# A fused transformer layer on eight cores: fillers, queues and weight loads of the early slots moved, and exponents of the drain taken two banks at a time

**Profile.** How to read it: one execution, slowest core, us unless ns; L and a number is a source line. 1 busy time by engine, 2 the same in 40 slices (tenths; PEclk the granted TensorE clock), 3 DMA queues, 4 the chain that set the end, 5 groups by cost and what they waited for, 6 DMA issues and landing times.

```text
span 192.7 us, 3403 instructions; the slowest of 8 cores (183.1 to 192.7 us)
## 1 busy us (share of the span) xinstructions
PE 176.5 (92%) x1291; PEld 100.6 (52%) x1291; DVE 128.2 (67%) x288; ACT 106.1 (55%) x201; POOL 34.1 (18%) x49
## 2 busy tenths in 40 slices
PE   7788779898399989998999989999999999999991
PEld 2333435432122334433444433445999999898891
DVE  1867876677166799999998993327629966423442
ACT  0425332766256799999789799822443625452320
POOL 8037932735003900000000000000000000000000
PEclk9999965555555699999999999859999999999999
DMA  3724132769310201100000000000000000100001
GB/s 96 177 55 82 41 108 62 150 160 301 101 44 5 82 3 53 32 7 0 5 3 5 0 7 1 3 0 0 2 3 0 0 3 0 54 0 3 0 2 54
DMA packets 8083, 8.22 MB, mean 43 GB/s; under 512 B 1721, under 2 KB 6017, under 8 KB 7938
## 3 DMA queue, kind: packets, MB, share of 16 engines
q1 hardware_dynamic: 7696, 7.40, 14.8%
q10 hardware_dynamic: 370, 0.60, 1.3%
HBM read 3.67 MB, written 0.52 MB: 22 GB/s over the span
## 4 chain that ended last, share of the span: by engine, by line
PE 65%; SPq 14%; DMA 7%; DVE 4%; POOL 4%; ACT 2%; issue 2%; DVEq 0%; POOLq 0%
PE PS L650 17%; PE PS L763 15%; PE PS L632 14%; SPq L365 11%; PE PS L673 5%; PE PS L675 4%; PE PS L674 4%; DMA probs<-in_consts 4%; PE PS L516 3%; DVE rowmax L947 3%; DMA x_in<-in_x 2%; ACT probs L835 1%; PE PS L511 1%; POOL const_rows L464 1%; SPq L377 1%
## 5 line engine op out<-in xcount | busy, mean ns | idle before, releaser
L947 DVE TENSOR_REDUCE rowmax<-PS 128x2 f32<-128x1024 f32 x64 | 75.3, 1220 | 18.4 <-PE PS L617 18.1
L835 ACT ACTIVATE probs<-PS 128x512 f32<-128x512 f32 x128 | 67.7, 595 | 19.7 <-PE PS L632 18.8
L650 PE MATMUL PS<-probs,V 128*32 128x256 f32 x512 | 47.8, 452 | 1.7 <-ACT full L843 1.7
L632 PE MATMUL PS<-Qst,Kst 32*128 32x512 f32 x128 | 41.8, 575 | 4.6 <-DMA Qst<-nm_lo 3.5
L617 PE MATMUL PS<-Kst,Qst 32*128 32x512 f32 x128 | 37.7, 590 | 1.7 <-DMA Qst<-whole_lo 0.7
L632 PEld LDWEIGHTS PS<-Qst,Kst 32*128 32x128 f32 x128 | 17.5, 210 | 33.3 <-ACT probs L835 14.2
L895 ACT ACTIVATE probs<-PS,b 128x512 f32<-128x512 f32 x28 | 19.2, 688 | 21.3 <-PE PS L675 20.7
L1019 DVE SCALAR_TENSOR_TENSOR x_in<-PS,weight,x_in 128x128 f32<-128x128 f32 x56 | 15.8, 344 | 20.2 <-PE PS L763 20.1
L763 PEld LDWEIGHTS PS<-w,probs 128*128 128x128 f32 x224 | 26.8, 192 | 1.0
L763 PE MATMUL PS<-w,probs 128*128 128x128 f32 x224 | 27.0, 275 | 0.0
L650 PEld LDWEIGHTS PS<-probs,V 128*32 128x32 f32 x512 | 11.0, 116 | 20.8 <-ACT probs L835 11.1
(11 more groups left out here) (104 smaller groups left out, 144.7 us busy)
## 6 DMA issues: line engine op xcount, KB each, us to landing
w<-in_w SPq DMA_DIRECT2D x1, 1024.0 KB, 10.0
Kst<-whole_hi SPq DMA_DIRECT2D x14, 64.0 KB, 2.1
Qst<-whole_hi SPq DMA_DIRECT2D x14, 64.0 KB, 2.1
x_in<-in_x SPq DMA_DIRECT2D x2, 256.0 KB, 5.1
probs<-in_consts ACTq DMA_DIRECT2D x1, 512.0 KB, 7.8
out<-x_in SPq DMA_DIRECT2D x2, 256.0 KB, 2.3
Kst<-whole_lo SPq DMA_DIRECT2D x7, 64.0 KB, 2.1
Qst<-whole_lo SPq DMA_DIRECT2D x7, 64.0 KB, 2.1
```

Of the source, the lines that this page charges most:

```text
L632: pe.matmul(st_bank(J * w + i), Kst[b][rows, g, q * P:(q + 1) * P], Qst[b][rows, g, :], start=True, stop=True).then_inc(st_ready, 1)
L650: last = pe.matmul(ctx_bank[32 * j:32 * j + 32, queries], values[:, at:at + 32], probs[:, w % PROBS_RING, j, queries], start=first, stop=l ...
L835: act.activation(probs[:, w % PROBS_RING, B_HEADS[i], :], st_bank(n), ACT.Exp)\
L947: dve.reduce_max(rowmax[k % 2][:, 2 * p:2 * p + 2, q], PS[:, 2 * p:2 * p + 2, :], AX_X).then_inc(max_taken, 1)
```

**Starting point.**

| | us |
|---|---|
| median of 3 runs | 196.36 (195.36 to 197.42) |
| the profiled execution's own time | 194.51 |
| its span on the slowest core (core 3) | 192.7 |
| spans of cores 0 to 7 | 187.4, 183.7, 183.2, 192.7, 186.6, 183.1, 188.4, 183.4 |
| granted TensorE clock of cores 0 to 7, share of full | 0.914, 0.923, 0.931, 0.875, 0.914, 0.959, 0.916, 0.933 |

**Reference program.**

```
xn = layernorm(x)                                    # x: 16 x 512 x 128, f32
Q, K, V = lora_linear(xn) as 16 heads of 8           # W, bias, rank-8 LoRA
s = Q K^T / sqrt(8) + slope_h * (key - query)        # ALiBi
x = x + xn + rezero * lora_linear(softmax(s) V)
xf = layernorm(x)
p = softmax(xf @ gate_w + gate_b); keep the top 2 of 8 experts
x = x + sum_e w_e * (relu(xf @ w1_e + b1_e) @ w2_e + b2_e)
```

**Modification.** Both expert weight arrays are issued on SyncE's queue ahead of the constants, before any stacking. SyncE no longer stacks group 2: ScalarE's queue does, in slot 2. The parts that are rounded (`whole_hi`) go out on `hi_ready`, without waiting for the remainders. Fillers sit on other sides of the early slots; sides 11 to 14 get two matmuls each on constant data, whose result nobody reads. The second sequence is normalised by ScalarE, not GpSimd, and V's copy has a buffer of its own. In the drain two ScalarE instructions of 1024 columns replace four of 512 in a step.

```diff
--- before.py
+++ after.py
@@ -88,7 +88,7 @@
 
 def small_in_slot(t):
 
-    names = {-1: ["xn0"], 1: ["v0"], 2: ["xn1"], 5: ["v1"], 25: ["ctx0_0"], 26: ["ctx0_1"], 27: ["attn0"],
+    names = {-1: ["xn0"], 1: ["v0"], 2: ["xn1"], 4: ["v1"], 25: ["ctx0_0"], 26: ["ctx0_1"], 27: ["attn0"],
              29: ["out0"], 35: ["x2_0"], 36: ["gate0"]}.get(t, [])
     if t >= QT and t % QT == 0 and t // QT <= STEPS // QT:
         names = [f"max{t // QT - 1}"] + names
@@ -108,8 +108,10 @@
     return SMALL.index(name)
 
 
-V_IN_SLOT = (1, 5)
-WHOLE_IN_SLOT = {0: 1, 3: 2, 4: 3}
+V_FROM_SIDE = (2, 9)
+XN1_SIDE = 4
+WHOLE_FROM_SIDE = {1: 0, 2: 5, 3: 7}
+WARM_SIDES = {11: 2, 12: 2, 13: 2, 14: 2}
 
 
 def ring_tiles():
@@ -199,6 +201,8 @@
         stats = sb("stats", [P, B * QT, 6])
         mv = sb("mv", [P, B * QT, 2])
         nr = sb("nr", [P, 4, B * QT])
+        shift = sb("shift", [P, QT])
+        v_in = sb("v_in", [P, B, S])
         full = sb("full", [P, 4, S])
         lo_rows_hi = sb("lo_rows_hi", [P, 2, S], F32R)
         Qst = [sb(f"Qst{b}", [P, G, S], F32R) for b in range(B)]
@@ -282,7 +286,7 @@
         stored = sem("stored")
 
         def v_copy(b):
-            return full[:, b, :]
+            return v_in[:, b, :]
 
         def whole_bank(m):
             return PS[:, (CTX_BANK, RING_BANKS[0], RING_BANKS[1], CTX_BANK)[m], :]
@@ -324,6 +328,21 @@
         def st_bank(n):
 
             return PS[:, DRAIN_BANKS[n % J] if in_drain(n) else ring_bank(n), :]
+
+        def place_group(eng, k):
+
+            b, g = k // G, k % G
+            heads = slice(PART_ROWS * g, PART_ROWS * (g + 1))
+            for i, (stack, his, lo) in enumerate(((Kst[b], (0, 2), 1), (Qst[b], (0, 1), 2))):
+                m = 2 * b + i
+
+                eng.wait_ge(hi_ready, m + 1)
+                for n in his:
+                    eng.dma_start(stack[n:P:KINDS, g, :].bitcast(F32), whole_hi[heads, m, :].bitcast(F32))\
+                       .then_inc((k_placed, q_placed)[i][k], 16)
+                eng.wait_ge(parts_ready[b], i + 1)
+                eng.dma_start(stack[lo:P:KINDS, g, :].bitcast(F32), whole_lo[heads, m, :].bitcast(F32))\
+                   .then_inc((k_placed, q_placed)[i][k], 16)
 
         block = ctx.enter_context(nc.Block())
 
@@ -350,23 +369,12 @@
             sp.dma_start(gate_b[:, :], d["gate_b"].broadcast_to([P, E])).then_inc(gate_in, 16)
             sp.dma_start(b1[:, :], d["b1T"]).then_inc(b_in, 16)
             sp.dma_start(b2[:, :], d["b2"]).then_inc(b_in, 16)
+            sp.dma_start(w1[:, :, :], d["w1"].rearrange("e c h -> c e h")).then_inc(w1_in, 16)
+            sp.dma_start(w2[:, :, :], d["w2"].rearrange("e (k p) c -> p (e k) c", p=P)).then_inc(w2_in, 16)
             sp.wait_ge(consts_ready, 1)
             place_consts(0)
 
-            def place_group(k):
-
-                b, g = k // G, k % G
-                heads = slice(PART_ROWS * g, PART_ROWS * (g + 1))
-                for i, (stack, parts) in enumerate(((Kst[b], (whole_hi, whole_lo, whole_hi)), (Qst[b], (whole_hi, whole_hi, whole_lo)))):
-                    m = 2 * b + i
-
-                    sp.wait_ge(parts_ready[b], i + 1)
-                    for n, part in enumerate(parts):
-                        sp.dma_start(stack[n:P:KINDS, g, :].bitcast(F32), part[heads, m, :].bitcast(F32))\
-                          .then_inc((k_placed, q_placed)[i][k], 16)
-
-            for k in range(1, G - 1):
-                place_group(k)
+            place_group(sp, 1)
 
             for k in range(STEPS // QT):
                 b, g, m = k // G, k % G, k % 2
@@ -377,12 +385,10 @@
                     sp.dma_start(Qst[b][row:P:HEAD_ROWS, g, :].bitcast(F32), part[:, :].bitcast(F32))\
                       .then_inc(negmax_placed[m], 16)
                 if k == 0:
-                    place_group(G - 1)
+                    place_group(sp, G - 1)
                     place_consts(1)
-                    sp.dma_start(w1[:, :, :], d["w1"].rearrange("e c h -> c e h")).then_inc(w1_in, 16)
-                    sp.dma_start(w2[:, :, :], d["w2"].rearrange("e (k p) c -> p (e k) c", p=P)).then_inc(w2_in, 16)
                 if k + G < GROUPS:
-                    place_group(k + G)
+                    place_group(sp, k + G)
 
             for b in range(B):
 
@@ -431,7 +437,7 @@
                 pool.tensor_tensor(whole_lo[:, m, :], full[:, m, :], whole_hi[:, m, :].bitcast(F32), ALU.subtract)\
                     .then_inc(parts_ready[m // 2], 1)
 
-            def normalise_x1():
+            def scales_of_x1():
 
                 var, y, a, c = (nr[:, i, QT:] for i in range(4))
                 pool.wait_ge(x1_seed, 2)
@@ -441,10 +447,8 @@
                     link(pool.tensor_tensor(a, a, var, ALU.mult))
                     link(pool.tensor_scalar(a, a, -0.5, 1.5, ALU.mult, ALU.add))
                     link(pool.tensor_tensor(y, y, a, ALU.mult))
-                link(pool.tensor_scalar(c, mv[:, QT:, 0], -1.0, None, ALU.mult))
-                for q in range(QT):
-                    last = pool.tensor_scalar(xn[1][:, q, :], x_in[1][:, q, :], c[:, q:q + 1], y[:, q:q + 1], ALU.add, ALU.mult)
-                last.then_inc(x1_normalised, 1)
+                link(pool.tensor_tensor(c, mv[:, QT:, 0], y, ALU.mult))
+                link(pool.tensor_scalar(shift[:, :], c, -1.0, None, ALU.mult))
 
             def scale_by_rezero():
                 pool.wait_ge(rest_in, 16 * 3)
@@ -462,7 +466,7 @@
             pool.wait_ge(v_clear, 2 * B)
             pool.wait_ge(consts_in, 16)
             pool.tensor_copy(const_rows[:, :], consts).then_inc(consts_ready, 1)
-            normalise_x1()
+            scales_of_x1()
             split_lo(0)
             split_lo(1)
             place_v(0)
@@ -697,18 +701,22 @@
                 project_first(n)
             project_whole(0)
 
-            def fill_side(t, side):
-
-                if t in WHOLE_IN_SLOT:
-                    project_whole(WHOLE_IN_SLOT[t], side)
-                for b, at in enumerate(V_IN_SLOT):
-                    if t == at and side == 0:
+            def fill_side(n):
+
+                for m, first in WHOLE_FROM_SIDE.items():
+                    if n - first in (0, 1):
+                        project_whole(m, n - first)
+                for b, first in enumerate(V_FROM_SIDE):
+                    if n == first:
                         fill(f"v{b}")
                         v_half(b, 0)
-                    if t == at and side == 1:
+                    if n == first + 1:
                         pass_small(f"v{b}")
-                if t == 2 and side == 0:
+                if n == XN1_SIDE:
                     pass_small("xn1")
+                if n in WARM_SIDES:
+                    pe.wait_ge(hi_ready, WHOLE)
+                    keep_warm(WARM_SIDES[n], CTX_BANK)
 
             for t in range(SLOTS):
                 w = t - LAG
@@ -732,8 +740,7 @@
                         weigh(unit // 2, unit % 2)
                     if side == 0 and names and names[0].startswith("max"):
                         pass_small(names.pop(0))
-                    if t < LAG:
-                        fill_side(t, side)
+                    fill_side(2 * t + side)
                     if t == STEPS + LAG and side == 0:
                         hidden(EARLY_IN_SLOT[t])
                 if t >= LAG:
@@ -814,7 +821,6 @@
             def copy_v(b):
                 act.wait_ge(small_filled, small_before(f"v{b}") + 1)
 
-                act.wait_ge(parts_ready[0], b + 1)
                 act.activation(v_copy(b), small_of(f"v{b}"), ACT.Copy).then_inc(small_emptied, 1)
 
             def negate_max(k):
@@ -834,6 +840,30 @@
                     act.wait_ge(probs_used, 2 * (w - PROBS_RING + 1))
                 act.activation(probs[:, w % PROBS_RING, B_HEADS[i], :], st_bank(n), ACT.Exp)\
                    .then_inc(probs_ready, 1)
+
+            def exp_pair(w, side):
+                n = J * w + 2 * side
+                act.wait_ge(st_ready, n + 2)
+                if side == 0:
+
+                    act.wait_ge(probs_used, 2 * (w - PROBS_RING + 1))
+                bank, first = DRAIN_BANKS[2 * side], B_HEADS[2 * side]
+                act.activation(probs[:, w % PROBS_RING, first:first + 2, :], PS[:, bank:bank + 2, :], ACT.Exp)\
+                   .then_inc(probs_ready, 2)
+
+            def exp_side(w, side):
+                if in_drain(J * w):
+                    exp_pair(w, side)
+                else:
+                    exp_tile(w, 2 * side)
+                    exp_tile(w, 2 * side + 1)
+
+            def normalise_x1():
+                act.wait_ge(x1_newton, 4 * NEWTON + 2)
+                for q in range(QT):
+                    last = act.activation(xn[1][:, q, :], x_in[1][:, q, :], ACT.Identity, bias=shift[:, q:q + 1],
+                                          scale=nr[:, 1, QT + q:QT + q + 1])
+                last.then_inc(x1_normalised, 1)
 
             def copy_ctx(c):
```

(23 more changed lines are left out.)

**After the run.** Run time went down by 6.6%.

| | before | after |
|---|---|---|
| median of all runs, us | 196.35 (4 runs, 195.36 to 197.42) | 183.29 (4 runs, 182.92 to 184.30) |
| ratio | | 0.934 (95% interval 0.928 to 0.9405) |
| profiled execution: own time, span of the slowest core | 194.51, 192.7 | 184.3, 182.5 |
| its other cores | 183.1 to 188.4 | 176.9 to 182.2 |
| mean span of the eight cores in it | 186.1 | 180.0 |

The kernel is 13.1 us faster.

The account below looks back on a forecast made before the run. In the changed stretch the slowest core was taken as bound first by transfers, then by TensorE at half clock. -3.5 - 2 + 3 - 5 - 0.3 = -7.8 us gave 188.5 us, range 181 to 195 us.

Parts of the forecast that it names:

- the stall: TensorE idles 3.49 us for the second group's maxima, SyncE standing behind the weights; early weights remove it on every core: 3.5 us.
- the returned clock: With the stall gone and extra matmuls, the slowest core's clock rises some 8 sides sooner, 8 x 0.6 = 5 us.
- an earlier slot 6: Before slot 6 TensorE waits 0.78 us for V's copy; fillers one side forward start it about 2 us sooner, an estimate.
- Extra matmuls: cost up to 3 us: Eight more matmuls on constant data in sides 11 to 14 cost up to 3 us at half clock.
- Drain: 0 to 0.5 us: In the drain, joining ScalarE's exponents, 12 of which already run in 6.04 us, is worth 0 to 0.5 us.
- The way to the other side: Early 2 MB delay constants 3 to 4 us, one core half-clocked ten sides longer: about 198 us; slower by over 1%: 0.07.
- first and third term: First: second group's wait for maxima goes, 3.5 us; third: extra matmuls cost up to 3 us, earlier full clock gives 5.

**Why the prediction was right, and which terms were mis-sized.**

The time fell from 196.35 to 183.29 us, by 13.1 us; in two later groups the kernel before took 194.78 and 195.86 us. The main cause is two parts of the change together: the two weight transfers moved ahead of the constants, and the eight extra matmuls on constant data. With the transfers put back late, all else as changed, the kernel took 194.91 us, 11.6 us more (8.2 by the kept medians). Without the extra matmuls it took 189.81 us, 6.5 us more (4.7 by the kept medians, with one kept run). With both put back it took 193.72 us, 1.1 us less than the kernel before beside it. Early weights alone in the old kernel gave 4.8 us (195.86 to 191.02). From there to the changed kernel without the extra matmuls it is 1.2 us, which is inside the scatter of the two, and the extra matmuls, last, gave 6.5 us.

The forecast was 188.5 us with a range of 181 to 195. The time lies inside, and the direction and the two main mechanisms, the stall and the returned clock, were right. One step, an earlier slot 6, missed, and the sum of 7.8 us was 5 us too small. Term by term:

- **The wait for the second group's maxima goes: 3.5 us.** Right in kind and too small. With late weights SyncE stood behind them, and the second group began at 48.4 to 52.7 us however early TensorE was ready. Moving the transfers alone gave 4.8 us. The forecast took the wait of the slowest core; in the same execution core 5, which had lost the clock last and so arrived first, waited 6.7 us. And it left out what follows a wait: with the weights late in the changed kernel the clock fell at 48 to 51 us on all eight cores and stayed at half for 7 to 14 us. With that wait filled by 20 extra matmuls, the weights still late, the mean core took 185.1 us instead of 188.3. The wait did not go on every core, as the forecast had it: in the changed kernel core 1 still waited 1.98 us and lost the clock behind it, at 42.9 us.
- **Slot 6 about 2 us sooner from the moved fillers.** This step missed. The first maxima of slot 6 began at 36.6 us (median of eight cores) against 35.9 us before, and at 39.6 against 35.9 us on the slowest cores. With only the weights moved it was 37.1 us in the median: the constants landed 8.9 us after their issue instead of 7.9, on the slowest core 10.0 instead of 7.8. There GpSimd's splitting began 2.1 us later with them, and TensorE's wait for V's copy grew from 0.9 to 2.9 us. With everything but the extra matmuls it was 35.6 us, and 35.9 us in a kernel that differs from the changed one in the drain alone, so differences below 1 us say little; a gain of 2 us is not there. Without this term the sum would have been 5.8 us, so that it brought the forecast nearer to the measured time is luck.
- **Extra matmuls: cost up to 3 us, clock back 8 sides sooner, worth 5 us.** Right in kind, with the returned clock priced too low: the net of 2 us measured 6.5 us. No row was given for the 3 us. In the changed kernel the eight matmuls take 3.1 us of TensorE's time on core 4. What they give back can be read on core 4 with them and without them. Without them it was at half clock from 21.9 to 66.3 us, with them from 17.4 to 41.3 us. From the 17th to the 31st row maximum it took 25.0 us without and 16.3 us with them: 14 sides, 1.79 against 1.16 us each, so 8.7 us instead of 5. It had reached the 17th 3.2 us later, and 2.7 us of that stood already at the 11th, ahead of the first extra matmul, where its clock had fallen 4.6 us sooner. The last maximum began 5.7 us earlier (103.4 against 109.1 us), and the core ended 5.6 us earlier.
- **Drain: 0 to 0.5 us.** It is 0. With four exponents a step again the kernel took 184.26 us (182.21 to 185.32) against 183.29 (182.92 to 184.30), which is no clear difference, and from the last row maximum to the end the cores at full clock took 79.0 to 79.1 us either way. Seven joined exponents took 7.06 us, 1.01 us each, and twelve single ones 6.04 us, 1.01 us a pair; TensorE had no gap either way.
- **The way to the other side**, late constants and a core longer at half clock, was half real: two cores lost the clock at 17 us, where before none had lost it ahead of 22 us, and they are the slowest of the profiled execution (182.2 and 182.5 us). The extra matmuls cut the other end off.

What the forecast did not see is that its first and third term are not two terms. A wait that a transfer sets cannot be shortened by a faster TensorE. With the weights late, the second group began at 51.0 us in the mean of eight cores with the extra matmuls and at 50.8 us without them, and no gain of them is shown (194.91 us with, 193.72 without, mean core spans 188.3 and 188.1). And a returned clock can be lost again in such a wait. Five cores of the kernel before, and all eight of the changed kernel with late weights, came to the empty wait at full clock, and all 13 lost it.

The forecast also did not see a second fall of the clock, and it plays a part in the measured time. In the profiled execution before, the slowest core worked at half clock again from 124.1 to 130.9 us and took 81.6 us behind its last row maximum, where its neighbours took 78.6 to 78.8 us. No core of the changed kernel's profiled execution did so. But with only the drain's exponents put back two of eight did, so that this is an effect of the change is not shown.

Why the clock returns at so different times without the extra matmuls is open. In 32 core traces of four kernels without them, half clock ended between 38 and 66 us, in 14 of them after 55 us; in 32 traces of four kernels with them, 28 had it back by 41.6 us. The Trainium skill ("TensorE: Matmul & The Clock Gate", the section on the HAM clock gate) says that the gate sets the clock by how busy the engine has been, idle meaning half rate. The falls behind the empty wait, and their absence on seven of eight cores when it was filled, agree with that. The core that was 100% busy by its records for 30 us at half clock does not, and neither does the second fall, ahead of which TensorE was busy 100% for 7 us; there the measurement decides, and what the gate answered to was not tried.

**What to carry to other kernels.**

Look for the transfer that sets when a stage can start, and move it off that queue before giving the engines more speed: until then a faster core only waits longer. On several cores, judge a change by its slowest core, and look at when each core's clock rises and falls. Here eight extra matmuls, 3.1 us of TensorE's time, were worth 6.5 us as long as no long wait came behind them, and nothing that could be shown when one did. And size a barrier's wait on the core that reaches it first.

**What the runs showed of the hardware that was not expected.**

**A constant load that lands late slows VectorE.** GpSimd copies the constants when they land, for 1.88 us. In the changed kernel this copy now overlaps a scaling of 128x128 on VectorE on three cores, among them core 4:

```profile
15.14 1.88 POOL L468 CAST const_rows<-probs 64x2048 fp32r<-64x2048 f32 x1 [10.25 <-DMA probs<-in_consts]
...
16.05 1.06 DVE L1109 TENSOR_SCALAR WT<-WT 128x128 f32<-128x128 f32 x1
...
17.25 1.09 PE L610 MATMUL PS<-xnT,WT 128*128 128x256 f32 x2 [0.57 <-DVE WT L1109]
```

Before, the copy was over before the scaling began, on core 3:

```profile
12.61 1.88 POOL L464 CAST const_rows<-probs 64x2048 fp32r<-64x2048 f32 x1 [7.72 <-DMA probs<-in_consts]
...
16.16 0.21 DVE L1074 TENSOR_SCALAR WT<-WT 128x128 f32<-128x128 f32 x1
```

The scaling takes 1.06 us instead of 0.21, and ends at 17.11, just after the copy at 17.02. On cores 0 and 7 it took 1.08 and 1.02 us and also ended 0.09 us after the copy; on the five cores whose copy ended by 16.1 us it took 0.22. In the old kernel with only the weights moved it took 0.34 and 0.55 us on the two cores whose copy ended latest, and ended 0.1 us after it there too. On two of the three the clock fell at 17 us. The Trainium skill ("SBUF — State Buffer", on the shared port pair) says that VectorE in some modes and GpSimd lock a pair of ports for a whole instruction and the other blocks; the ends of the two instructions agree. That this made the clock fall is not shown: core 7 had the same wait and kept it until 24.5 us, and two cores of another kernel lost it at 18.4 us without one.

**A transfer on one queue delays a transfer on another.** The constants (512 KB, ScalarE's queue) were issued at 4.0 to 5.2 us. In the four kernels with the weights late they landed 7.9 to 8.3 us after their issue (medians of eight cores). In the four with 2 MB issued on SyncE's queue 2 to 5 us behind them it was 8.9 to 9.6 us. Single cores overlap: 6.8 to 10.1 us and 7.5 to 10.5 us. The Trainium skill ("DMA: Bandwidth & Descriptors", Queues, rings and completion order) says that each DMA engine takes turns between the queues that have work for it, which agrees.

**The clock also fell with TensorE busy.** Core 3 of the kernel before, three windows. A row is the window, its length, busy us and instructions of PE, PEld, DVE, ACT and POOL, the granted clock, the DMA share and GB/s:

```profile
117.00:120.60 3.60, 3.60 (x38) 1.45 (x34) 0.69 (x3) 3.60 (x8) 0.00 (x0) 1.00 0.00 0
120.60:124.00 3.40, 3.40 (x32) 1.84 (x30) 1.32 (x4) 2.66 (x6) 0.00 (x0) 1.00 0.02 5
124.00:127.50 3.50, 3.50 (x22) 1.26 (x21) 0.37 (x2) 2.29 (x5) 0.00 (x0) 0.51 0.00 0
```

TensorE was busy 100% in the 7 us ahead of the fall at 124.1 us, and core 0 did the same work at full clock throughout. The fall came on 7 of 32 core traces without the extra matmuls and on 4 of 32 with them, at 113 to 124 us, for 3.4 or 6.8 us. Such a core took some 1.5 to 3 us more behind its last row maximum than the others of its kernel (78.6 to 79.1 us), and in five of the eight profiled executions the slowest core was one of them. What sets it off is open.
